# Attention: slots of two heads by 512 queries, value products of four heads together

**Trace summary.** One profiled execution on the slowest core, in us unless ns is written; L12 is line 12 of the kernel. 1 busy time (PEld: TensorE's weight loads), 2 busy tenths in 40 slices (PEclk: granted clock), 3 DMA queues, 4 the chain that ended last, 5 costly groups with the idle time before them and its releaser, 6 DMA issues. The chain is left out here.

```text
span 12752.8 us, 110118 instructions
## 1 busy us (share of the span) xinstructions
PE 10223.5 (80%) x34979; PEld 4779.7 (37%) x35105; DVE 7109.6 (56%) x8170; ACT 4387.5 (34%) x5655; POOL 4616.9 (36%) x2514
## 2 busy tenths in 40 slices
PE   5599999999999998616666767666676766999999
PEld 4322222222222576402333333333333324666666
DVE  2344444444443221238999999999999994222222
ACT  1023323333333212104444444444444442333333
POOL 7500101000010231265777777777777671000000
PEclk5589999999999768858888888888888888999999
DMA  2210110101010001220000000000000000000000
GB/s 83 52 28 16 26 21 18 28 16 31 16 18 13 20 9 51 67 71 0 4 4 4 4 4 4 4 4 4 4 7 4 4 2 19 9 8 8 8 8 9
DMA packets 211128, 225.62 MB, mean 18 GB/s; under 512 B 29193, under 2 KB 163505, under 8 KB 210248
## 3 DMA queue, kind: packets, MB, share of 16 engines
q1 hardware_dynamic: 182008, 169.50, 6.2%
q0 software_dynamic: 28672, 50.72, 1.5%
HBM read 139.32 MB, written 88.87 MB: 18 GB/s over the span
## 5 line engine op out<-in xcount | busy, mean ns | idle before, releaser
L1910 DVE TENSOR_TENSOR_SCAN m_hb<-m_da,m_hb 128x2048 f32<-128x2048 f32 x448 | 2138.5, 4773 | 52.2 <-DVE m_hb L1902 3.3
L778 PE MATMUL a_acc<-a_pt,a_va 128*32 128x512 f32 x4096 | 2131.5, 613 | 6.4 <-DVE a_rope L687 4.4
L2017 PE MATMUL m_y<-m_hb,g_ident 128*128 128x512 f32 (+1 forms) x4096 | 2019.7, 634 | 37.4 <-DVE m_dtx L1853 33.3
L655 DVE TENSOR_REDUCE a_tops<-a_work 128x1 f32<-128x512 f32 x2048 | 1373.9, 689 | 1176.7 <-PE a_work L742 1163.5
L592 ACT ACTIVATE a_pt<-a_score 128x1024 f32<-128x1024 f32 x1024 | 1048.8, 1024 | 2389.1 <-PE a_score L769 2383.3
L1806 ACT ACTIVATE m_da<-m_dt,m_decay 128x1023 f32<-128x1023 f32 (+2 forms) x1536 | 1096.3, 781 | 910.9 <-DVE m_hb L1910 575.6
L2017 PEld LDWEIGHTS m_y<-m_hb,g_ident 128*128 128x128 f32 x4096 | 911.7, 227 | 834.7 <-issue 682.8
L1902 DVE TENSOR_TENSOR m_hb<-m_work,m_dtx 128x2048 f32<-128x2048 f32 x448 | 1022.8, 2283 | 310.5 <-PE m_work L2005 169.9
L2244 DVE SCALAR_TENSOR_TENSOR t_h<-t_down,t_comb,t_h 128x128 f32<-128x128 f32 x1024 | 288.2, 343 | 1573.1 <-PE t_down L2300 1573.1
L546 POOL TENSOR_TENSOR a_rope<-a_rope 128x1024 f32<-128x1024 f32 x32 | 75.1, 2347 | 2979.7 <-DVEq L673 2979.7
L2005 PE MATMUL m_c<-m_bc,m_pick 128*128 128x512 bf16 (+1 forms) x1009 | 324.8, 422 | 939.3 <-DVE m_hb L1915 938.5
(11 more groups left out here) (283 smaller groups left out, 12411.2 us busy)
## 6 DMA issues: line engine op xcount, KB each, us to landing
part_rows<-a_parts SPq DMA_DIRECT2D x32, 768.0 KB, 3.8
a_qs<-part_rows SPq DMA_DIRECT2D x96, 256.0 KB, 8.7
a_ks<-part_rows SPq DMA_DIRECT2D x96, 256.0 KB, 8.5
slots_x<-e_zeros SPq DMA_DIRECT2D x20, 512.0 KB, 4.8
x_rows<-slots_x SPq DMA_DIRECT2D x16, 640.0 KB
slots_y<-x_outs SPq DMA_DIRECT2D x16, 640.0 KB, 4.5
first_layer_out<-g_h SPq DMA_DIRECT2D x16, 512.0 KB, 3.3
m_hl<-first_layer_out SPq DMA_DIRECT2D x16, 512.0 KB, 4.0
```

Of the source, the lines that this page charges most:

```text
L655: ins = nc.vector.tensor_reduce(tops[:, c, col:col + 1], work[:, cols], AX_X, ALU.max)
L778: ins = nc.tensor.matmul(acc[32 * hq:32 * hq + 32, c * HALF:(c + 1) * HALF], va[k][:, i, h, :], pt[:, s % RING, c * HALF:(c + 1) * HALF], ...
L1910: nc.vector.tensor_tensor_scan(every, da[:, r].rearrange("p d c -> p (d c)"), every, 0.0, ALU.mult, ALU.add).then_inc(s_scan, 1)
L2017: ins = nc.tensor.matmul(yps[:, d, c:c + wd], g.ident[:], hb[:, u % 2, d, at:at + wd], start=(v == 0 and m == 0), stop=(v == UNITS[s] - 1 ...
```

**Starting point.**

- median of 3 runs: 12738.58 us (12737.57 to 12756.43)
- span of the profiled execution: 12752.8 us
- TensorE (PE) busy in it: 10223.5 us, 80%
- VectorE (DVE) busy: 7109.6 us, 56%
- ScalarE (ACT) busy: 4387.5 us, 34%
- GpSimd (POOL) busy: 4616.9 us, 36%
- value matmuls on PE (L778): first at 688.2 us, last at 4211.3 us

**Task.**

```python
q, k, v = (x @ Wqkv.T + bqkv) split into 3 x 8 heads x 16
q, k = rope(q), rope(k)
attn = softmax(einsum('bhqd,bhkd->bhqk', q, k) * 16 ** -0.5)
out = einsum('bhqk,bhkd->bhqd', attn, v)          # then heads joined
return out @ Wproj.T + bproj
```

**Patch.** A slot now is two heads by one key tile by 512 queries. The score tile and the ring entry of a slot hold the two heads side by side. Two slots together hold four heads for the same key tile and the same 512 queries, and their four value products are issued one after the other, once per two slots, in the slot after them; each goes to its own 32 columns of TensorE and its own 32 partitions of `acc`. The semaphore of the values counts once per four products. The copies out of `acc`, the uses that follow them, and the first slot with maxima move by one or two slots.

```diff
@@ -411,13 +411,14 @@
         LAST = BATCH - 1
         MAXES = [("max", h, i) for h in range(HEADS) for i in range(TPB)]
         QK = [("turn",), ("q", 0), ("q", 1), ("q", 2), ("q", 3)]
-        LAG, END_MAXES = 6, 57
+        LAG, END_MAXES = 7, 57
+        GROUPS = SLOTS // 2
         NORM_SLOT = 35
         QK_SLOTS = (37, 39, 40, 49, 50)
 
         def place(slot):
 
-            return slot // (SLOTS // 2), slot % (SLOTS // 2) // QUAD, slot % QUAD
+            return slot // (SLOTS // 2), slot % (SLOTS // 2) // QUAD, slot % QUAD // 2, slot % 2
 
         def schedule(b):
 
@@ -425,9 +426,9 @@
             if b < LAST:
                 at[1][0].append(("v",))
             if b > 0:
-                for s, u in zip((2, 3, 4), (("out", 1), ("heads",), ("proj",))):
+                for s, u in zip((4, 5, 6), (("out", 1), ("heads",), ("proj",))):
                     at[s][0].append(u)
-            at[34][0].append(("out", 0))
+            at[36][0].append(("out", 0))
             if b < LAST - 1:
                 for s, u in zip(QK_SLOTS, QK):
                     at[s][0].append(u)
@@ -574,7 +575,7 @@
 
             def copy_out(n, used, split):
 
-                act.wait_ge(s_pv, n * (SLOTS // 2) + SLOTS // 2)
+                act.wait_ge(s_pv, n * (GROUPS // 2) + GROUPS // 2)
                 if used is not None:
                     act.wait_ge(s_ready, used)
                 if split is not None:
@@ -587,12 +588,12 @@
                 for s in range(SLOTS):
                     n = b * SLOTS + s
                     act.wait_ge(s_score, n + 1)
-                    if prev or s >= RING:
-                        act.wait_ge(s_pv, n - RING + 1)
+                    if (prev or s >= RING) and s % 2 == 0:
+                        act.wait_ge(s_pv, b * GROUPS + (s // 2 - RING // 2 + 1))
                     nc.scalar.activation(pt[:, s % RING, :], score[s % 2][:], ACT.Exp, scale=HD ** -0.5).then_inc(s_exp, 1)
-                    if s == 0 and prev:
+                    if s == 1 and prev:
                         copy_out(b * 2 - 1, None, b * 10 + (20 if more else 10))
-                    if s == SLOTS // 2:
+                    if s == SLOTS // 2 + 1:
                         copy_out(b * 2, (base + outs[1]) * 2 + 2 if prev else None, None if prev else 20)
                     for use in plan[s][0] + plan[s][1]:
                         consume(u, use, 1 - k if use[0] == "v" else None)
@@ -679,7 +680,7 @@
                             nc.vector.bn_stats(g.stat[:, bass.ds(tile, 1), :], g.h[:, bass.ds(tile, 1), :])
 
             def copy_out(n, used, split):
-                dve.wait_ge(s_pv, n * (SLOTS // 2) + SLOTS // 2)
+                dve.wait_ge(s_pv, n * (GROUPS // 2) + GROUPS // 2)
                 if used is not None:
                     dve.wait_ge(s_ready, used)
                 if split is not None:
@@ -757,29 +758,34 @@
                                 ins = nc.tensor.matmul(o, rowb[0:1, 2, :], rowb[0:1, 1, :], start=False, stop=True)
                     ins.then_inc(s_ready, 1)
 
-            def scores(b, k, s, c, reused):
-
-                quad, i, hq = place(s)
-                h = quad * QUAD + hq
-                if c == 0:
+            def scores(b, k, s, m, reused):
+
+                quad, i, c, pair = place(s)
+                h = quad * QUAD + pair * 2 + m
+                if m == 0:
                     if s == 0:
                         pe.wait_ge(s_mld, b * 16 + 16)
                     if reused:
                         pe.wait_ge(s_exp, b * SLOTS + s - 1)
-                ins = nc.tensor.matmul(score[s % 2][:, c * HALF:(c + 1) * HALF], ks[k][:, h, i * P:(i + 1) * P],
+                ins = nc.tensor.matmul(score[s % 2][:, m * HALF:(m + 1) * HALF], ks[k][:, h, i * P:(i + 1) * P],
                                        qs[k][:, h, c * HALF:(c + 1) * HALF], start=True, stop=True)
-                if c:
+                if m:
                     ins.then_inc(s_score, 1)
 
-            def values(b, k, s, c):
-
-                quad, i, hq = place(s)
-                h = quad * QUAD + hq
-                ins = nc.tensor.matmul(acc[32 * hq:32 * hq + 32, c * HALF:(c + 1) * HALF], va[k][:, i, h, :],
-                                       pt[:, s % RING, c * HALF:(c + 1) * HALF], start=(i == 0), stop=(i == TPB - 1),
-                                       tile_position=(0, 32 * hq))
-                if c == 1:
-                    ins.then_inc(s_pv, 1)
+            def values(b, k, n, prev):
+
+                quad, i, c, _ = place(2 * n)
+                pe.wait_ge(s_exp, b * SLOTS + 2 * n + 2)
+                if n % (GROUPS // 2) == 0 and (prev or n):
+                    done = b * 2 + n // (GROUPS // 2)
+                    pe.wait_ge(s_oa, done)
+                    pe.wait_ge(s_od, done)
+                for hq in range(QUAD):
+                    slot, m = (2 * n + hq // 2) % RING, hq % 2
+                    ins = nc.tensor.matmul(acc[32 * hq:32 * hq + 32, c * HALF:(c + 1) * HALF],
+                                           va[k][:, i, quad * QUAD + hq, :], pt[:, slot, m * HALF:(m + 1) * HALF],
+                                           start=(i == 0), stop=(i == TPB - 1), tile_position=(0, 32 * hq))
+                ins.then_inc(s_pv, 1)
 
             def main(b, k, base, plan, prev, more):
                 u = base
@@ -795,21 +801,18 @@
                         for m, use, c in gaps[n]:
                             produce(u + m, use, row_of(use, b), 1 - k, halves=(c,))
 
-                    for c in range(2):
-                        among(c)
+                    for m in range(2):
+                        among(m)
                         if s + 1 < SLOTS:
-                            scores(b, k, s + 1, c, prev or s >= 1)
+                            scores(b, k, s + 1, m, prev or s >= 1)
                         elif more:
-                            scores(b + 1, 1 - k, 0, c, True)
+                            scores(b + 1, 1 - k, 0, m, True)
                     among(2)
-                    pe.wait_ge(s_exp, b * SLOTS + s + 1)
-                    if s % (SLOTS // 2) == 0 and (prev or s):
-                        n = b * 2 + s // (SLOTS // 2)
-                        pe.wait_ge(s_oa, n)
-                        pe.wait_ge(s_od, n)
-                    values(b, k, s, 0)
+                    if s % 2 == 0 and s:
+                        values(b, k, s // 2 - 1, prev)
+                    elif s == 0 and prev:
+                        values(b - 1, 1 - k, GROUPS - 1, True)
                     among(3)
-                    values(b, k, s, 1)
                     u = u + len(plan[s][1])
 
             pe.wait_ge(s_load, 7 * 16)
@@ -819,9 +822,10 @@
             pe.wait_ge(s_bias, 1)
             for n, (use, r) in enumerate(START):
                 produce(n, use, r, r, n == 0)
-            for c in range(2):
-                scores(0, 0, 0, c, False)
+            for m in range(2):
+                scores(0, 0, 0, m, False)
             rows(main, pe)
+            values(LAST, LAST % 2, GROUPS - 1, True)
             for n, use in enumerate(TAIL):
                 produce(TAIL_BASE + n, use, LAST, None)
 
```

**Predicted.** Attention was taken as bound by TensorE. 0.66 us fewer changes and 1.29 us overlap, less 0.65 us waiting, net 1.3 us on 512 pairs, 670 us, less about 50 us: 12,120 us, range 11,900 to 12,580.

**Outcome.** Faster: a run takes 9.0% less time than it did.

| | before | after |
|---|---|---|
| median | 12747.08 us (4 runs, 12737.57 to 12756.43) | 11597.05 us (4 runs, 11594.53 to 11604.7) |
| span of the profiled execution | 12752.8 us | 11602.9 us |
| attention, from the first value matmul to the last | 688 to 4212 us | 691 to 3068 us |
| PE busy in attention | 3437.92 of 3524 us | 2039.35 of 2377 us |

The change makes the kernel faster: the ratio of after to before is 0.9099, with an interval of [0.9087, 0.9112]. Of the 1150 us all but some 3 lie in attention, which is 1147 us shorter in the two profiled executions.

A forecast was written before the change was run, and what follows sets the result against it.

The forecast's parts named there:

- five steps instead of two: Value products in attention: second instruction runs beside the next product's first, five steps instead of eight, 1.29 us less; three chances in four.
- this way, near 11,600 us: Value products: all first instructions overlap too, a group takes two steps, reductions set the pace; one chance in twenty.
- The terms that should cancel: Per two slots in attention: 0.66 us less for fewer changes of kind against 0.65 us more waiting for reductions.
- fewer changes between score and value matmuls: TensorE in two slots with maxima: two changes of kind left of eight, about 0.11 us each, 0.66 us less.
- maxima crowded together: Two of four maxima per pair come between scores, 0.22 us matmuls meeting 0.69 us reductions: about 0.65 us of waiting.
- the case without overlap: Value products do not overlap: some 12,600 to 12,740 us, or about 12,800 if waits run 0.1 us over per pair.
- the maxima's way through memory: End of row, made shorter for the maxima's way through memory: with slots of two maxima, about 50 us lost.

**Why the forecast was right in direction and wrong in size.**

The forecast was 12,120 us, in a range of 11,900 to 12,580; the kernel took 11,597.05 us, below the range. The gain was 1150 us where some 620 were forecast. A batch below is the four value products of two slots, a row one of the 16 batch entries, and PE is TensorE.

**The main cause is that the value products of four heads run at once in the four column groups of TensorE.** Each product is two instructions that fill 32 of the 128 columns. Eight instructions of four products of one column group, back to back, take 3.56 us; the same eight in four column groups take 1.00 us. With the batching kept and all four products in one group the kernel took 12758.91 us; so different groups are worth 12,759 - 11,597 = 1162 us, all of the gain. Over attention the products kept PE busy for 1911.7 us in one group and for 584.3 us in four. They have to stand side by side: with the four groups kept but a score matmul between each two products it took 12791.32 us, and with two and two together 11918.48 us, in one run.

**The step that failed: five steps instead of two.** The forecast let the second instruction of a product run beside the first of the next product, but held the first of the next back until then: five steps of 0.43 us instead of eight, 1.29 us less per batch. The trace shows that four instructions start within 0.03 us, and the other four together 0.45 us later: two steps. That is 2.56 us less per batch, twice the term forecast; on 512 batches 1311 us. The forecast named this way, near 11,600 us, but gave it one chance in twenty, since it let no product start before the first instruction of the one ahead of it was through. No row of before could bear that out, for before no two products of different groups stood next to each other; a step on which half of the gain hung deserved a wider chance. That the measured time lies 3 us from those 11,600 us is in part luck: the forecast worked out no sum for it and put the loss to the reductions of the maxima alone, while 118 us were lost in waits elsewhere, as shown below. The trace does not tell which product a matmul belongs to, so that each wave holds one instruction of each product is inferred from the overlap, and whether the program lays the halves out that way or TensorE takes them so stays open.

The Trainium skill, "TensorE: Matmul & The Clock Gate", Part 3 (Measured speedup vs the span model), gives the span of matmuls in different tiles as that of one plus about 4 ns for each further one; here one, two and four products took 0.98, 0.98 and 1.00 us, which agrees in kind, with some 7 ns for each further product of the four in place of 4. Taken for whole products, which are two instructions each, that rule would have forecast the batch at about the length of one product.

**The terms that should cancel did, in sum.** The forecast put 0.66 us less for fewer changes between score and value matmuls against 0.65 us more for maxima crowded together, per batch. The kernel with all products in one column group has both and no overlap: 12,759 us against 12,746 before, a ratio of 1.0011. In it the waits of the weight loads for a reduction of the maxima rose from 282.8 to 577.9 us, and PE's idle time in attention from 86 to 220 us, while PE's busy time fell from 3437.92 to 3321.49 us. The size of each term by itself was not measured. So the forecast for the case without overlap, 12,600 to 12,740 us, was only a little too low, and no gain came from batching as such.

**What was given back.** Of 1311 us 1162 came out. PE's idle time in attention rose from 220 us with one column group to 338 us with four, by 118 us. These are PE's waits with one column group (total us, times, longest):

```profile
PE a_work L743 <- DVE a_tops L656: 79.7, 302, 0.6
...
PE a_score L770 <- issue: 21.6, 5, 4.6
...
PE a_work L743 <- DMA a_ks<-part_rows: 8.7, 1, 8.7
```

In the changed kernel the wait for reductions is the same (79.2), the wait for the keys' transfer is 68.4, the wait before scores without a shown releaser 59.2, and that for the maxima's transfer, which PE did not have with one column group, 26.8 us. These three account for the rise: 60 + 38 + 27 = 125 us, less some 6 us by which smaller waits fell. The other some 30 of the 149 us lost were not traced to a cause; the granted clock over attention, 0.92 against 0.97 with one column group, may hold them. A row takes about 149 us instead of 220, and the transfers for the next row are not done when it begins. The forecast had seen only the maxima's way through memory.

The wait without a releaser comes five times, each time where the program's loop over the rows starts another round (line 471). This is the first of them in the changed kernel, and then the DMA queues from 1141.2 to 1154.3 us, in it (packets, MB, share of 16 engines):

```profile
1154.40 1.03 PE L770 MATMUL a_score<-a_qs,a_ks 99*128 99x512 bf16 x2 [13.25 <-issue]
...
q1 hardware_dynamic: 804, 1.96, 99.9%
q8 instruction: 1, 0.02, 0.9%
```

In each of the five lies one packet of the queue that the profile names `instruction`, and PE goes on 1.5 to 2.0 us after it has landed. So it is in the kernel before and with one column group, in all five waits of each. There the packet starts 0.3 to 1.1 us into the wait, and a wait lasts 3.9 to 4.7 us; in the changed kernel it starts some 9.8 us into four of them, which last 13.2 us, and 2.7 us into the fifth, of 6.4 us. That PE waits there for program code fits all 15 waits, but no run tested it. Why the packet starts so late stays open: the DMA engines were as full in the first of the shorter waits of the kernel before (103.4%).

**The next limit.** With each reduction of the maxima 0.26 us shorter the changed kernel took 11370.61 us in one run, 226 us less. The forecast had right that the reductions hold TensorE when products overlap in full. They do not set the pace alone: VectorE was busy for 1435 of the 2377 us of attention. Nor is the wait new with the overlap, for with one column group it was as long (79.7 us). Whether the kernel before would gain from shorter reductions was not tried.

**What to carry to other kernels.**

Matmuls that fill a quarter of TensorE's columns are worth issuing back to back with those of the other quarters: here a block of one, two or four products cost nearly the same, and a score matmul between each two lost it all. Before a gain is forecast from a freed engine, look at what its faster pace catches up with: here the transfers at the border of the rows, which a row 71 us longer had mostly hidden, with the reductions of another engine as the next limit within a row.

**What the runs showed of the hardware.**

- Four float32 products (two instructions each, 128 x 32 weights, 512 columns) took 1.00 us in four column groups and 3.56 us in one, at a granted clock of 1.00 in both stretches. One product alone, or two in two groups, took 0.98 us.
- The loads of the weights of the second four began within 0.05 us of the first four's start and were through 0.16 us after it, while those four matmuls were running.
- At a row's border PE stood idle for 7 of 10 us, and the granted clock was 0.77, 0.67, 0.84 and 0.53 in the four stretches of 10 us from there, and 1.00 after them; these are means, the upper level of 2.4 GHz counting as 1.00 and the lower of 1.2 GHz as 0.50. TensorE was busy for all 10 us of the third and of the fourth of these stretches. Over all of attention it was 0.92, against 0.97 before.
- Where the program's loop starts another round, PE went on 1.5 to 2.0 us after a packet of the `instruction` queue had landed, in 15 waits of 15 in three kernels. The wait was up to 13.25 us in the changed kernel and at most 4.7 us in the kernel before.
